# A feature-interaction network on one core: the turning of the table rows goes from VectorE and partition copies to TensorE

## The diff under test

`rows` is laid out by tile and then field, so that four fields of one tile are 128 elements on end. TensorE turns them: for each chunk of 4 fields it makes four transposes, one a tile, into one PSUM bank (`ps_turn`), and ScalarE copies the bank in one go to `field_rows` (the last chunk, of 2 fields, to `pair_rows`). VectorE's transposes of rows, the tile `rows_T`, ScalarE's copies square by square and the 16 DMAs from SyncE are gone. The bank of `ps_turn` is found by cutting the banks of `ps_copy` from 4 to 3. TensorE's queue and ScalarE's order are new: a chunk is turned when its fields have landed and the bank has been emptied, its matmuls come one chunk later, and the last chunk is turned behind the first two blocks of pairs. The groups are written as `STEPS`, still four of four tiles.

```diff
-GROUPS = 4
+
+WHOLE = ([(0, 4), (4, 8), (8, 12), (12, 14), (14, 16)] + [(f, f + 1) for f in range(16, 26)],
+         [(0, 4), (4, 8), (8, 10), (10, 12), (12, 13), (13, 14)] + [(f, f + 1) for f in range(14, 26)])
 FINE = [(0, 4), (4, 6), (6, 8), (8, 10), (10, 12)] + [(f, f + 1) for f in range(12, 26)]
-
-UNITS = [[(0, 4), (4, 8), (8, 12), (12, 14), (14, 16)] + [(f, f + 1) for f in range(16, 26)]] * (GROUPS - 1) + [FINE]
-
-STAGES = [[(0, 4), (4, 8), (8, 10), (10, 12), (12, 13), (13, 14)] + [(f, f + 1) for f in range(14, 26)]] * (GROUPS - 1) + [FINE]
+STEPS = [(g, 0, 4) + WHOLE for g in range(3)]
+STEPS += [(3, 0, 4, FINE, FINE)]
...
+
+
+    POOL_STAGE = len(STEPS[LAST_STEP][4]) - 2
+    POOL_TILES = (STEPS[LAST_STEP][2] - STEPS[LAST_STEP][1]) // 2
...
-        rows = sb("rows", [P, 2, NF, K, E])
-        rows_T = sb("rows_T", [P, CH, PER, K, Q])
+        rows = sb("rows", [P, 2, K, NF, E])
         field_rows = sb("field_rows", [P, MOVED, QUADS, K, Q])
-        prod = sb("prod", [P, PRODS, K * MOST * E])
...
-        ps_copy = ps("ps_copy", [P, COPIES, PER, K, E])
+        ps_copy = ps("ps_copy", [P, COPIES, BANK])
...
+        ps_turn = ps("ps_turn", [P, K, P])
...
-            r = ROUNDS - 1
-            first, end = MOVES[SP_MOVE]
-            sp.wait_ge(rows_turned, CH * r + end)
-            sp.wait_ge(lz_summed, MOVED * (r - 1) + end)
-            for q in range(QUADS):
-                for u in range(PER):
-                    sp.dma_start(field_rows[Q * u:Q * (u + 1), first:end, q, :, :].rearrange("p c k b -> p c (k b)"),
-                                 rows_T[Q * q:Q * (q + 1), first:end, u, :, :].rearrange("p c k b -> p c (k b)"))\
-                        .then_inc(rows_moved, DMA)
...
                         nc.gpsimd.indirect_dma_start(
-                            rows[:, r % 2, f, k, :], None, table_rows,
+                            rows[:, g % 2, k, f, :], None, table_rows,
                             bass.IndirectOffsetOnAxis(ap=which[:, t, f:f + 1], axis=0),
-                        ).then_inc(landed[r][unit_of(r, f)], DMA)
...
                 for g in range(first, end):
-                    u = unit_of(r, g)
-                    own = ps_copy[:, (NU * r + u) % COPIES, g - UNITS[r][u][0], 0:tiles, :].rearrange("p k (o e) -> p k o e", o=1)
+                    u = unit_of(i, g)
+                    own = copies(i, u)[:, g - units[u][0], 0:k1 - k0, :].rearrange("p k (o e) -> p k o e", o=1)
                     at = pairs_before(g) - pairs_before(first)
-                    ins = nc.vector.tensor_tensor(products(r, s)[:, 0:tiles, at:at + g + 1, :],
-                                                  own.broadcast_to([P, tiles, g + 1, E]),
-                                                  rows[:, r % 2, 0:g + 1, 0:tiles, :].rearrange("p f k e -> p k f e"), ALU.mult)
+                    ins = nc.vector.tensor_tensor(products(i, s)[:, 0:k1 - k0, at:at + g + 1, :],
+                                                  own.broadcast_to([P, k1 - k0, g + 1, E]),
+                                                  rows[:, group % 2, k0:k1, 0:g + 1, :], ALU.mult)
                 ins.then_inc(multiplied, 1)
...
-            def turn_rows(r, j):
-
-                n = chunk_fields(j)
-                for u in range(unit_of(r, PER * j), unit_of(r, PER * j + n - 1) + 1):
-                    first, end = UNITS[r][u]
-                    dve.wait_ge(landed[r][u], DMA * K * (end - first))
-                if r:
-                    dve.wait_ge(rows_laid, NM * (r - 1) + move_of(j) + 1)
-                nc.vector.transpose(rows_T[:, j, 0:n, :, :].rearrange("p f k b -> p (f k b)"),
-                                    rows[:, r % 2, PER * j:PER * j + n, :, :].rearrange("p f k e -> p (f k e)"))\
-                    .then_inc(rows_turned, 1)
-
-            def turn_pairs(r, m):
...
-            for r in range(ROUNDS):
-                for s in range(len(STAGES[r]) + 1):
-                    if s < len(STAGES[r]):
-                        for j in range(CH):
-
-                            if s == stage_of(r, UNITS[r][unit_of(r, PER * j + chunk_fields(j) - 1)][0]):
-                                turn_rows(r, j)
-                        if r < ROUNDS - 1 or s != POOL_STAGE:
-                            multiply(r, s)
+            for i, (g, k0, k1, units, stages) in enumerate(STEPS):
+                for s in range(len(stages) + 1):
+                    if s < len(stages) and (i < LAST_STEP or s < POOL_STAGE or s == len(stages) - 1):
+                        multiply(i, s)
                     if s:
-                        add_up(r, s - 1)
+                        add_up(i, s - 1)
...
-            def copy_fields(r, u):
-
-                first, end = UNITS[r][u]
-
-                n = NU * r + u - COPIES
+            def copy_fields(i, u):
+
+                g, k0, k1, units, stages = STEPS[i]
+                first, end = units[u]
+
+                n = UNITS_TO[i] + u - COPIES
                 if n >= 0:
-
-                    before = r if u >= COPIES else r - 1
-                    last = UNITS[before][n - NU * before][1] - 1
-                    act.wait_ge(multiplied, NS * before + stage_of(before, last) + 1)
-                act.wait_ge(landed[r][u], DMA * K * (end - first))
-                nc.scalar.copy(ps_copy[:, (NU * r + u) % COPIES, 0:end - first, :, :],
-                               rows[:, r % 2, first:end, :, :]).then_inc(copied, 1)
-
-            def lay_rows(r, m, q):
-
-                first, end = MOVES[m]
-                if q == 0:
-                    act.wait_ge(rows_turned, CH * r + end)
-                    if r:
-                        act.wait_ge(lz_summed, MOVED * (r - 1) + end)
-                for u in range(PER):
-                    ins = nc.scalar.copy(field_rows[Q * u:Q * (u + 1), first:end, q, :, :],
-                                         rows_T[Q * q:Q * (q + 1), first:end, u, :, :])
-                if q == QUADS - 1:
-                    ins.then_inc(rows_laid, 1)
-
-            def lay_last_rows(r):
-                act.wait_ge(rows_turned, CH * (r + 1))
-                if r:
-                    act.wait_ge(lp_summed, (TAIL + 1) * r)
-                for q in range(QUADS):
-                    for u in range(LAST):
-                        ins = nc.scalar.copy(pair_rows[Q * u:Q * (u + 1), TAIL, q, :, :],
-                                             rows_T[Q * q:Q * (q + 1), MOVED, u, :, :])
-                ins.then_inc(rows_laid, 1)
+                    before = next(b for b in range(len(STEPS)) if n < UNITS_TO[b + 1])
+                    last = STEPS[before][3][n - UNITS_TO[before]][1] - 1
+                    act.wait_ge(multiplied, STAGES_TO[before] + stage_of(before, last) + 1)
+                has_landed(act, i, u)
+                nc.scalar.copy(copies(i, u), rows[:, g % 2, k0:k1, first:end, :].rearrange("p k f e -> p f k e")).then_inc(copied, 1)
+
+            def lay_rows(i, j):
+
+                g, k0, k1, units, stages = STEPS[i]
+                n = chunk_rows(j)
+                act.wait_ge(rows_turned, CH * i + j + 1)
+                if g and is_first(i):
+                    if j < MOVED:
+                        act.wait_ge(lz_summed, MOVED * (g - 1) + j + 1)
+                    else:
+                        act.wait_ge(lp_summed, (TAIL + 1) * g)
+                places = field_rows[0:n, j, :, k0:k1, :] if j < MOVED else pair_rows[0:n, TAIL, :, k0:k1, :]
+                nc.scalar.copy(places, ps_turn[0:n, k0:k1, :].rearrange("p k (q b) -> p q k b", b=Q)).then_inc(rows_laid, 1)
...
-            for r in range(ROUNDS - 1):
-                for u, (first, end) in enumerate(UNITS[r]):
-                    copy_fields(r, u)
-                    if r and first == 0:
-                        lay_last_pairs(r - 1)
-                        make_hidden0(r - 1)
-                    if r and first == 4:
-                        make_hidden1(r - 1)
-                    if r and first == 8:
-                        make_scores(r - 1)
-                    if first in (14, 16, 17, 18):
-                        lay_rows(r, 0, (14, 16, 17, 18).index(first))
-                    if 20 <= first < 23:
-                        lay_pairs(r, 0, first - 20)
-                    if first == 23:
-                        lay_rows(r, SP_MOVE, 0)
-                    if first == 24:
-                        lay_rows(r, SP_MOVE, 1)
-                for q in range(2, QUADS):
-                    lay_rows(r, SP_MOVE, q)
-                for u in range(PLACES):
-                    lay_pairs(r, 1, u)
-                lay_last_rows(r)
-
-
-            r = ROUNDS - 1
-            for u, (first, end) in enumerate(UNITS[r]):
-                if u != POOL_STAGE:
-                    copy_fields(r, u)
-                if first == 0:
-                    lay_last_pairs(r - 1)
-                    make_hidden0(r - 1)
-                if first == 4:
-                    make_hidden1(r - 1)
```

(184 more changed lines are left out.)

66 lines of the change are left out of this document (30 added, 36 removed).

## The computation

```python
embed = tables[jnp.arange(26)[None, :], sparse_inputs]   # 2048 x 26 x 32, float32
p   = jnp.einsum('bfe,bge->bfg', embed, embed)           # 26 x 26 products of rows
l_z = jnp.einsum('bfe,feh->bh', embed, w_z)              # h = 256
l_p = jnp.einsum('bfg,fgh->bh', p, w_p)
l_1 = relu(concatenate([l_z + l_p + l_b, dense_inputs], axis=-1))   # 256 + 13
h   = relu(l_1 @ W1 + b1)                                # 128
out = sigmoid(h @ Wf + bf)                               # 2048 x 1
```

## Where the time went without the edit

| what | figure |
| --- | --- |
| time of the profiled execution, its span | 550.73 us, 548.6 us |
| busy: VectorE / GpSimd / ScalarE / TensorE | 416.9 / 408.7 / 140.9 / 134.0 us |
| GpSimd, gathers (L273), 416 issues | 393.2 us busy, 945 ns each; 128.5 us idle before them, 125.8 of it issue |
| VectorE, multiplications (L334) and sums (L354) | 194.1 and 195.2 us |
| VectorE, 28 transposes of rows (L365) | 18.6 us, 663 ns each |
| ScalarE, copies to `field_rows` (L467) x112, and of the last rows to `pair_rows` (L478) x32 | 58.7 and 9.5 us |
| TensorE in the last group: 8 matmul instructions on `pair_rows` from 520.50 us | 6.37 us (clock 0.50 at 520 to 524 us) |
| TensorE, second layer from 542.90 us, 8 instructions in pairs of | 0.70, 0.59, 0.59, 0.59 us |
| TensorE, last layer from 545.02 us, 4 instructions | 1.04 us |
| last gather issued / last copy of a field to PSUM | 522.35 / 526.28 us |
| SyncE's 16 moves of rows in the last group | 521.55 us, lasting 10.34 us |
| ScalarE, 12 copies of pairs to their partitions from 531.79 us | 3.68 us |

### Its profile

The page is one execution under the profiler, slowest core; times in us unless marked ns, Lnnn a source line. Parts: engine busy times, 40 slices in busy tenths (PEclk is TensorE's granted clock), DMA queues, the critical chain, the costliest instruction groups (busy, mean ns, idle before and its releaser), DMA issues.

```text
span 548.6 us, 1696 instructions
## 1 busy us (share of the span) xinstructions
PE 134.0 (24%) x204; PEld 49.3 (9%) x204; DVE 416.9 (76%) x247; ACT 140.9 (26%) x337; POOL 408.7 (75%) x430
## 2 busy tenths in 40 slices
PE   0000000414334100070355200051532600006067
PEld 0000000201101000020121000020210100002023
DVE  3204199998992369998996419999899547999995
ACT  0000004404551021704452010340455110250324
POOL 6777777777777777777777777777777777777792
PEclk9999999976567555575765555556566655557569
DMA  6122222122112222232112223222112232312220
GB/s 155 14 14 13 13 13 14 13 13 14 14 12 13 13 13 13 13 14 13 13 14 14 13 13 13 13 14 14 13 13 13 14 13 13 13 14 13 13 42 1
DMA packets 19448, 9.50 MB, mean 17 GB/s; under 512 B 9824, under 2 KB 19437, under 8 KB 19437
## 3 DMA queue, kind: packets, MB, share of 16 engines
q0 software_dynamic: 13312, 6.84, 22.8%
q1 hardware_dynamic: 6126, 2.57, 2.0%
HBM read 8.85 MB, written 0.01 MB: 16 GB/s over the span
## 4 chain that ended last, share of the span: by engine, by line
POOL 69%; issue 23%; DVE 6%; DMA 1%; PE 1%; ACT 0%; ACTq 0%; POOLq 0%; DVEq 0%
POOL rows L273 66%; DVE pairs L354 3%; DVE prod L334 2%; POOL prod L289 2%; POOL prod L300 1%; DMA rows<-in_L_rec_tables,which 1%; PE ps_h L626 0%; DMA raw<-in_r_sparse_inputs 0%; DVE pair_rows L390 0%; PE ps_h L663 0%; ACT scores L536 0%; PE ps_copy L675 0%; ACT hidden L522 0%; ACTq L118 0%; DVE pairs_T L381 0%
## 5 line engine op out<-in xcount | busy, mean ns | idle before, releaser
L273 POOL DMA_INDIRECT rows<-in_L_rec_tables,which x416 | 393.2, 945 | 128.5 <-issue 125.8
L334 DVE TENSOR_TENSOR prod<-ps_copy,rows 128x1664 f32<-128x1664 f32 (+12 forms) x103 | 194.1, 1909 | 16.8 <-ACT ps_copy L456 16.7
L354 DVE TENSOR_REDUCE pairs<-prod 128x76 f32<-128x2432 f32 (+13 forms) x73 | 195.2, 2679 | 0.0
L611 PE MATMUL ps_h<-field_rows,wz 128*128 128x512 f32 x96 | 61.5, 808 | 291.8 <-ACT field_rows L467 286.5
L365 DVE STREAM_TRANSPOSE rows_T<-rows 128x512 f32<-128x512 f32 (+1 forms) x28 | 18.6, 663 | 98.1 <-DMA rows<-in_L_rec_tables,which 90.6
L456 ACT COPY ps_copy<-rows 128x128 f32<-128x128 f32 (+2 forms) x63 | 21.2, 336 | 273.4 <-DMA rows<-in_L_rec_tables,which 273.1
L626 PE MATMUL ps_h<-pair_rows,w_pair 96*128 96x512 f32 (+2 forms) x64 | 50.1, 943 | 98.0 <-ACT pair_rows L490 81.3
L467 ACT COPY field_rows<-rows_T 32x512 f32<-32x512 f32 (+1 forms) x112 | 58.7, 524 | 34.9 <-DVE rows_T L365 33.4
L611 PEld LDWEIGHTS ps_h<-field_rows,wz 128*128 128x128 f32 x96 | 24.6, 266 | 329.9 <-issue 294.3
L490 ACT COPY pair_rows<-pairs_T 32x256 f32<-32x256 f32 (+1 forms) x96 | 33.5, 349 | 62.8 <-DVE pairs_T L377 61.6
L626 PEld LDWEIGHTS ps_h<-pair_rows,w_pair 96*128 96x128 f32 (+2 forms) x64 | 17.6, 295 | 128.0 <-ACT pair_rows L490 68.7
(11 more groups left out here) (37 smaller groups left out, 31.1 us busy)
## 6 DMA issues: line engine op xcount, KB each, us to landing
rows<-in_L_rec_tables,which POOLq DMA_INDIRECT x416, 3.4
wz<-in_L_rec_w_z SPq DMA_DIRECT2D x1, 768.0 KB, 5.6
field_rows<-rows_T SPq DMA_DIRECT2D x16, 32.0 KB, 1.9
w_pair<-in_w_low SPq DMA_DIRECT2D x1, 288.0 KB, 5.3
w_back<-in_w_high SPq DMA_DIRECT2D x1, 288.0 KB, 5.5
raw<-in_r_sparse_inputs SPq DMA_DIRECT2D x1, 156.0 KB, 2.3
w<-in_L_rec_W SPq DMA_DIRECT2D x1, 128.0 KB
dense_in<-in_r_dense_inputs SPq DMA_DIRECT2D x1, 104.0 KB, 3.3
```

The source lines that it names most:

```text
L273: nc.gpsimd.indirect_dma_start(rows[:, r % 2, f, k, :], None, table_rows, bass.IndirectOffsetOnAxis(ap=which[:, t, f:f + 1], axis=0),).the ...
L334: ins = nc.vector.tensor_tensor(products(r, s)[:, 0:tiles, at:at + g + 1, :], own.broadcast_to([P, tiles, g + 1, E]), rows[:, r % 2, 0:g + ...
L354: nc.vector.tensor_reduce(pairs[:, 0:tiles, first:end], products(r, s)[:, 0:tiles, :, :], AX.X, ALU.add)\
L611: ins = nc.tensor.matmul(ps_h0[:, h, :], wz[:, j, h * P:(h + 1) * P], field_rows[:, j, :, :, :].rearrange("p q t b -> p (q t b)"), start=( ...
```

## Forecast, written ahead of the run

GpSimd's gathers were taken to bound the kernel, so only the end could move: 551.1 - 0.5 (earlier last pairs) + 2.1 (TensorE's slower clock) = 552.7 us. The prediction was 552.4 us, range 549.7 to 554.2 us.

## Measured

About level: a run takes 0.17% more time than it did.

The changed kernel takes 552.1 us (median of 22 runs, 551.29 to 553.26) against 551.21 us of the kernel before (22 runs, 550.67 to 551.85): a ratio of 1.0017, 95% interval 1.001 to 1.0023. It is slower by about 0.9 us. The profiled execution has a span of 549.8 us (548.6 before).

What follows compares the result with a forecast made beforehand.

Steps and rivals of the forecast that it cites:

- the gathers bound the kernel and cover what the change takes away: GpSimd's 416 gathers, 1.25 us each, issue until 522.35 us; VectorE's 18.6 us and ScalarE's 68 us lie almost all under them.
- at the end 0.5 us is won and no more: End: VectorE done near 537.4 us, but GpSimd's products and sums end at 538.5, so the last pairs turn about 0.5 us earlier.
- the new layout of the rows brings the two multiplying engines nothing: GpSimd's and VectorE's multiplications: the new layout spares neither engine an element, so no gain was counted.
- The way to a faster kernel: Clock stays up through gaps, GpSimd's multiplications gain about a microsecond from long runs: 549.5 us; faster by over 0.2%: 0.24.
- TensorE's clock is at half for the last matmuls on pairs: End: after an idle gap the clock falls to 0.50; four instructions take 3.2 us instead of 1.95, 1.3 us more.
- another 0.8 us in the second and last layer: Second and last layer (2.5 and 1.0 us): part runs at half speed until the clock is back, about 0.8 us more.
- The sum: Whole kernel: 551.1 - 0.5 + 2.1 = 552.7 us; the prediction itself was 552.4 us.
- The likeliest outcome by the forecast: Whole kernel: slower by over 0.2%, chance 0.46, against 0.30 for within 0.2% and 0.24 for faster.
- The length of the second gap: TensorE at the end: third block of pairs runs from about 534 to near 537 us, then 3 us of idleness follow.

## Afterwards

### Why the prediction was right

The main cause of the outcome: the changed kernel is slower by about 0.9 us (552.1 against 551.21 us) because TensorE's last matmuls on pairs run at 1.2 GHz instead of 2.4 GHz, and take 3.45 us instead of 1.95. A hole of some 5 us, in which the clock falls to 1.2 GHz, stood there before too (5.30 us, now 5.89). But then eight matmuls on fields and four on pairs followed it on end, for 6.85 us, and the clock was back about 3 us into them. With its rows turned early TensorE has done the field matmuls before the hole; only 3.78 us of matmuls follow it, and then a second hole of 2.08 us, right ahead of the last ones. The changed kernel with the four last field matmuls moved into the second gap takes 550.66 us and these matmuls 1.88 us; with twelve transposes in that gap that nobody reads it takes 550.6 us (the kernel before took 551.0 us beside these two). The kernel before, with the eight field matmuls that used to keep TensorE busy there left out, gets slower instead of faster: 553.18 us, its last matmuls on pairs 3.40 us. That TensorE has more to do in all, 171 us busy against 134, is not the cause: with 21 us of it left out in the second and third group the last matmuls on pairs took 3.75 us and the kernel 552.43 us.

- **The forecast was that the gathers bound the kernel and cover what the change takes away.** Right. The 416 indirect DMAs took 945 ns each before and after, 393.2 and 393.3 us, with the same pause of 0.3 us between them. VectorE's 18.6 us of transposes, 16.2 us of its busy time, turned into waiting: ahead of its multiplications and transposes it idled 114.9 us before, and 131.0 after. The 52.8 us that ScalarE lost (the 68 us of copies in the forecast less the new ones out of PSUM) bought nothing either. On TensorE's side, with some 21 us of its work in the second and third group left out, the changed kernel took 552.43 us, no less than with that work. The Trainium skill (Perfetto Trace Analysis, section "DMA Instruction — SWDGE (GPSIMD)") says that the profiled end of such an instruction is the end of making its descriptors and not of moving the data. The trace agrees as far as it goes: the last gather's record ends at 523.51 us, and the copy that waits for its rows starts at 526.55.
- **The forecast was that at the end 0.5 us is won and no more.** Right: the last matmuls on pairs begin 0.54 us earlier, counted from the start of GpSimd's multiplications. VectorE was expected to be done near 537.4 us; its last sum ends at 537.97 us instead of 539.04. That miss costs nothing, because GpSimd's part of the sums ends at 538.66 us and the next step needs both.
- **The forecast was that the new layout of the rows brings the two multiplying engines nothing.** Right: GpSimd's two multiplications took 5252 ns on average before and 5256 after, VectorE's 1909 and 1915. The way to a faster kernel (549.5 us) needed about a microsecond from GpSimd here and a clock that stays up through the gaps; neither came.
- **The forecast was that TensorE's clock is at half for the last matmuls on pairs, at 1.3 us.** Right in kind, a little small: 1.50 us. The forecast took half of what eight such instructions needed before, 6.37 us, as the price of four at half clock; but the clock rose during those eight (mean 0.68 from 524 to 527 us), so half of them is too little. Four that ran at 0.50 throughout took 3.75 us, in the changed kernel with less work in the second and third group; the 3.45 us here end at full clock. The clock fell while TensorE waited from 528.9 to 534.8 us, was at 0.50 when it began again, stayed there through 3.78 us of matmuls and the gap behind them, and came back after 543.5 us. The Trainium skill (TensorE: Matmul & The Clock Gate, section "What's actually happening") has the same two levels, 1.2 GHz idle and 2.4 GHz busy; the records of this case show these two alone.
- **The forecast was another 0.8 us in the second and last layer.** This is the term that was mis-sized: it was 0 in the profiled execution, where the clock came back inside the last matmuls on pairs and the chain of the second layer took 1.55 us (0.43, 0.43 and 0.69) against 1.56 before. The forecast also put this layer at 2.5 us, a sum of pairs of instructions that overlap; on the chain it is 1.56 us. In another kernel the term was there: with less work in the second and third group, and the same last group, the layer's chain took 2.14 us (0.85, 0.84 and 0.45). Whether some executions of the changed kernel pay it too is not shown; their wider spread, 551.29 to 553.26 us against 550.67 to 551.85, would fit.
- **The sum.** The forecast was 0.5 us won and 2.1 lost, 1.6 us in all; the two profiled executions show 0.54 won and 1.50 lost, 0.96 us, and the medians 0.9 us. The sum gave 552.7 us, and the forecast was set 0.3 us lower, at 552.4, without a term for it; that it lies only 0.3 us above the measured 552.1 us is in part luck. The range, 549.7 to 554.2 us, was wide enough for the way to a faster kernel as well. The likeliest outcome by the forecast, slower by over 0.2% (0.46), did not come: 0.17% lies in the band that had 0.30.
- **The length of the second gap was set at 3 us and was 2.08.** The matmuls ahead of it were set from about 534 to 537 us; they began at 534.77 us and took 3.78 us. It made no difference to the clock: even 1.59 us of idleness there, in the kernel before with its field matmuls left out, found it at 0.50 and left it there.

What stays open is when exactly the clock comes back: counted from the start of the last matmuls on pairs it took some 3 us in the profiled execution of the changed kernel and over 5 us in that of the kernel with less work in the second and third group. No run was made to tell what decides this.

### What to carry to other kernels

Where another engine's issuing bounds a kernel, taking 18.6 us off VectorE and 52.8 us off ScalarE buys only what lies behind the last issue, here half a microsecond; read that stretch alone and ask which of the inputs of its next step comes last. Delivering TensorE's data earlier is not free there: look at what TensorE did in the microseconds before its last matmuls, and if the change empties them, hold back independent matmuls and put them in the gap, as 550.66 us against 552.1 us shows. A tail on TensorE should be judged by the granted clock in its own windows, never by the mean of the run: that mean had a median of 0.65 in the changed kernel and 0.65 in both variants with the gap filled, though these were faster, and 0.68 in the kernel before with its matmuls left out, though that was the slowest.

### What the runs showed of the hardware that was not expected

Leaving out eight matmul instructions made a kernel slower by about 2.2 us (interval 1.4 to 2.9), and adding twelve transposes made another faster by about 1.4 us (ratio to the kernel before 0.9991 instead of 1.0017). After the first gap the clock stayed at 0.50 through more unbroken work than in the kernel before: there it was back before 536.5 us, about 3 us after TensorE began at 533.23; with the field matmuls moved into the gap TensorE worked on end from 534.72 us and the clock came back only shortly before 541 us, some 6 us later. With twelve transposes in the gap it worked from 535.69 us and the clock came back shortly before 541 us too, some 5 us later.
